# Attention slots: token scale ahead of the affine passes, the first square in its own slot, three GpSimd operations behind a square

## The diff under test

Three things move. On DVE, `token_scale(p - 2)` stands ahead of `affine_residual(p - 1)`, and its last four small operations become two (f1 = max(m, 1e-5) / 127, then its reciprocal). On POOL, the operations on the sum come ahead of the wait for the square, and one of those behind it is merged away: six operations become five, three of them behind the square. On ACT, the first square of a tile is done in the slot of its residual, ahead of the older tile's normalisation instead of behind it, and `quantize` comes ahead of both squares.

```diff
--- before.py
+++ after.py
@@ -353,17 +353,16 @@
                                 in_=x_fm[si, dc * 128:(dc + 1) * 128, :]).then_inc(xT_ld[si], 16)
 
             def layer_stats(p, o, sums_ev, sq_ev, done_ev):
-                g.wait_ge(sq_ev, p + 1)
-                g.tensor_scalar(out=L(p, o + 2), in0=L(p, o + 1), scalar1=1.0 / D, scalar2=EPS,
-                                op0=ALU.mult, op1=ALU.add)
                 g.wait_ge(sums_ev, p + 1)
                 g.tensor_scalar(out=L(p, o + 3), in0=L(p, o), scalar1=-1.0 / D, scalar2=None,
                                 op0=ALU.mult)
                 g.drain()
-                g.tensor_tensor(out=L(p, o + 4), in0=L(p, o + 3), in1=L(p, o + 3), op=ALU.mult)
+                g.tensor_scalar(out=L(p, o + 4), in0=L(p, o + 3), scalar1=L(p, o + 3), scalar2=EPS,
+                                op0=ALU.mult, op1=ALU.subtract)
                 g.drain()
-                g.tensor_tensor(out=L(p, o + 5), in0=L(p, o + 2), in1=L(p, o + 4),
-                                op=ALU.subtract)
+                g.wait_ge(sq_ev, p + 1)
+                g.tensor_scalar(out=L(p, o + 5), in0=L(p, o + 1), scalar1=1.0 / D,
+                                scalar2=L(p, o + 4), op0=ALU.mult, op1=ALU.subtract)
                 g.drain()
                 g.tensor_tensor(out=L(p, o + 6), in0=L(p, o + 5), in1=mhalfA[:], op=ALU.pow)
                 g.drain()
@@ -565,14 +564,11 @@
                 v.wait_ge(x1_ev, p + 1)
                 v.reduce_max(out=Q(p, 0), in_=wtile(p), axis=AX.X, apply_absolute_value=True)
                 v.drain()
-                v.tensor_scalar(out=Q(p, 1), in0=Q(p, 0), scalar1=1e-5, scalar2=None, op0=ALU.max)
-                v.drain()
-                v.reciprocal(out=Q(p, 2), in_=Q(p, 1))
-                v.drain()
-                v.tensor_scalar(out=Q(p, 3), in0=Q(p, 2), scalar1=127.0, scalar2=None,
-                                op0=ALU.mult).then_inc(qs_ev, 1)
-                v.wait_ge(qs_ev, p + 1)
-                v.reciprocal(out=f1cols[:, p:p + 1], in_=Q(p, 3)).then_inc(f1c_ev, 1)
+                v.tensor_scalar(out=f1cols[:, p:p + 1], in0=Q(p, 0), scalar1=1e-5,
+                                scalar2=1.0 / 127.0, op0=ALU.max, op1=ALU.mult
+                                ).then_inc(f1c_ev, 1)
+                v.wait_ge(f1c_ev, p + 1)
+                v.reciprocal(out=Q(p, 3), in_=f1cols[:, p:p + 1]).then_inc(qs_ev, 1)
 
             v.wait_ge(const_ld, 64)
             v.tensor_copy(out=identb[:], in_=identf[:]).then_inc(idb_ev, 1)
@@ -618,10 +614,10 @@
                                  axis=AX.X).then_inc(tot_ev, 1)
                 if 0 <= p < NTK and p % 4 == 0:
                     factors(p)
+                if 0 <= p - 2 < NTK:
+                    token_scale(p - 2)
                 if 0 <= p - 1 < NTK:
                     affine_residual(p - 1)
-                if 0 <= p - 2 < NTK:
-                    token_scale(p - 2)
                 if 0 <= p < NTK:
                     attn_residual(p)
                 if j == JM:
@@ -730,8 +726,6 @@
                 evict_g(0, ec)
             for j in range(NTK + LAG + 4):
                 p = j - LAG
-                if 0 <= p - 1 < NTK:
-                    square(p - 1, 1, 1, h1_ev, sq1_ev)
                 if j < NTK:
                     exps(j)
                     if j // 4 + 1 < 8:
@@ -746,10 +740,12 @@
                         abs_sum(u)
                 for i in tern_pieces(j):
                     tern_sign(i)
+                if 0 <= p - 2 < NTK:
+                    quantize(p - 2)
                 if 0 <= p - 1 < NTK:
                     square(p - 1, 11, 0, h2_ev, sq2_ev)
-                if 0 <= p - 2 < NTK:
-                    quantize(p - 2)
+                if 0 <= p < NTK:
+                    square(p, 1, 1, h1_ev, sq1_ev)
                 if 0 <= p - 1 < NTK:
                     normalize(p - 1)
             sc.wait_ge(f1T_mm, 1)
```

## What the kernel has to compute

```python
def _layernorm(x, axis=-1, eps=1e-5):
    m = jnp.mean(x, axis=axis, keepdims=True)
    v = jnp.var(x, axis=axis, keepdims=True)
    return (x - m) / jnp.sqrt(v + eps)
...
    att = jax.nn.softmax(jnp.einsum('bqd,bkd->bqk', q, k) * scaling, axis=-1)
    y = jnp.einsum('bqk,bvd->bqd', att, v)
    y = jnp.einsum('bqd,ed->bqe', y, w_fc) + b_fc
    h = x + y
    mu = jnp.mean(h, axis=-1, keepdims=True)
    var = jnp.var(h, axis=-1, keepdims=True)
    return (h - mu) * jax.lax.rsqrt(var + LN_EPS) * gamma + beta
...
    def act_quant(x):
        scale = 127.0 / jnp.clip(jnp.max(jnp.abs(x), axis=-1, keepdims=True), 1e-05)
        return jnp.clip(jnp.round(x * scale), -128, 127) / scale
...
    x = _layernorm(x + _L0_attn_ref(x, ...), axis=-1)
    x = _layernorm(x + _L0_ffn_ref(x, ...), axis=-1)
```

## Where the time went without the edit

| | before |
|---|---|
| time, median of 3 | 1767.85 us |
| lowest, highest | 1765.24, 1767.97 us |
| the profiled execution | 1771.36 us, span 1769.8 us |
| PE busy | 1434.1 us (81%) |
| DVE busy | 1306.8 us (74%) |
| ACT busy | 1073.4 us (61%) |
| POOL busy | 298.2 us (17%) |
| first and last normalisation (L701) start | 212.5 and 675.8 us |
| first matmul of the feed-forward stage (L914) | 700.06 us |

### Profiler output for the unedited kernel

One profiled execution on the slowest core, in us unless ns is written; L12 is line 12 of the kernel. 1 busy time (PEld: TensorE's weight loads), 2 busy tenths in 40 slices (PEclk: granted clock), 3 DMA queues, 4 the chain that ended last, 5 costly groups with the idle time before them and its releaser, 6 DMA issues.

```text
span 1769.8 us, 27460 instructions; the slowest of 8 cores (1754.3 to 1769.8 us)
## 1 busy us (share of the span) xinstructions
PE 1434.1 (81%) x8364; PEld 822.7 (46%) x8364; DVE 1306.8 (74%) x1915; ACT 1073.4 (61%) x1547; POOL 298.2 (17%) x645
## 2 busy tenths in 40 slices
PE   2879987787776202787999999999989989989987
PEld 0332333333332101564665665655755756746633
DVE  0351688888888763886997997987978978979951
ACT  0450476677777644655676766757756857757752
POOL 3000133334333341000101101100110111111021
PEclk9999899999998655998999999999999999999999
DMA  9976365735455656000021011101101111100111
GB/s 161 207 228 215 121 214 201 238 132 214 179 214 178 185 184 215 3 1 32 1 80 48 25 56 49 49 33 48 49 32 48 49 43 37 49 25 25 49 48 60
DMA packets 65843, 178.09 MB, mean 101 GB/s; under 512 B 4608, under 2 KB 29472, under 8 KB 61600
## 3 DMA queue, kind: packets, MB, share of 16 engines
q1 hardware_dynamic: 61216, 163.75, 27.0%
q0 software_dynamic: 4480, 12.58, 4.4%
HBM read 146.94 MB, written 41.96 MB: 107 GB/s over the span
## 4 chain that ended last, share of the span: by engine, by line
PE 24%; DVE 14%; issue 10%; ACT 10%; POOLq 1%; DVEq 1%; ACTq 0%; DMA 0%; POOL 0%; SPq 0%
PE psy L939 16%; PE psp L914 6%; ACT ab L1188 4%; DVE vb L1045 4%; DVE ub L1029 3%; ACT vb L1173 3%; DVE mx L1058 2%; DVE vb L1038 2%; DVE rb L1102 2%; ACT hb L1181 1%; PE psy L925 1%; PE psy L989 1%; DVE hb L1091 1%; ACT rb L1220 1%; ACT hq L1204 0%
## 5 line engine op out<-in xcount | busy, mean ns | idle before, releaser
L914 PE MATMUL psp<-xqF,tw 128*128 128x258 bf16 x4096 | 502.2, 274 | 34.0 <-DMA xqF<-xqs 17.3
L939 PE MATMUL psy<-tw,hq 128*128 128x512 fp8e4 x2048 | 496.2, 386 | 9.3 <-ACT hq L1204 9.3
L914 PEld LDWEIGHTS psp<-xqF,tw 128*128 128x128 fp8e4 x4096 | 397.2, 97 | 149.5 <-issue 46.7
L1173 ACT ACTIVATE vb<-ub,cbcol,cws 128x512 f32<-128x512 f32 x256 | 207.9, 812 | 235.8 <-DVE ub L1029 235.1
L402 PE MATMUL psp<-xT,GT 128*128 128x512 bf16 x1024 | 255.8, 414 | 79.1 <-ACT junk L684 52.0
L939 PEld LDWEIGHTS psy<-tw,hq 128*128 128x128 f16 x2048 | 202.4, 99 | 223.1 <-issue 34.9
L1029 DVE TENSOR_TENSOR ub<-psp,f1bc 128x516 f32<-128x516 f32 x256 | 177.5, 693 | 89.7 <-PE psp L914 89.7
L402 PEld LDWEIGHTS psp<-xT,GT 128*128 128x128 bf16 x1024 | 105.3, 105 | 221.9 <-issue 125.6
L1038 DVE SCALAR_TENSOR_TENSOR vb<-ub,cws,vb 128x512 f32<-128x512 f32 x256 | 192.0, 750 | 8.0 <-ACT vb L1173 6.7
L1045 DVE SCALAR_TENSOR_TENSOR vb<-ub,cws,vb 128x512 f32<-128x512 f32 x256 | 191.1, 747 | 0.9
L1058 DVE TENSOR_TENSOR mx<-ab,mx 128x512 f32<-128x512 f32 x248 | 171.0, 689 | 25.5 <-ACT ab L1188 25.4
(11 more groups left out here) (116 smaller groups left out, 1343.5 us busy)
## 6 DMA issues: line engine op xcount, KB each, us to landing
sta<-w1T SPq DMA_DIRECT2D x24, 1024.0 KB, 6.4
sta<-w2T SPq DMA_DIRECT2D x24, 1024.0 KB, 6.5
xt<-x_tm SPq DMA_DIRECT2D x32, 512.0 KB, 5.2
x1s<-wt SPq DMA_DIRECT2D x32, 512.0 KB, 2.9
rb<-x1s SPq DMA_DIRECT2D x32, 512.0 KB, 3.2
y<-rb SPq DMA_DIRECT2D x32, 512.0 KB, 2.7
xT<-x_fm POOLq DMA_DIRECT2D x16, 512.0 KB, 54.5
stb<-w1T SPq DMA_DIRECT2D x8, 1024.0 KB, 9.6
```

The lines of the kernel that those rows point to most:

```text
L914: mm = t.matmul(psp[n % 2][:, a * 512:a * 512 + UW], tw1[:, dc * H + c * 128:dc * H + c * 128 + 128], xqF[:, base:base + UW], start=(dc == ...
L939: return t.matmul(bank[:], hq[:, c * TT + sq * 128:c * TT + sq * 128 + 128], tw2[:, c * D + h * DH:c * D + (h + 1) * DH], start=False, sto ...
L1173: sc.activation(out=vb2(n), in_=ub2(n, 1, HW2), func=AF.Identity, scale=cwk(c, 1), bias=cbcol[:, c:c + 1]).then_inc(tap_ev, 1)
```

## Timing with the edit

Run time went down by 2.4%.

The changed kernel takes 1724.44 us (median; 1720.59 to 1726.08) against 1767.85 us before in the same comparison: a ratio of 0.9756, with a 95% interval of 0.9731 to 0.978. That is 43.4 us, 2.4% faster. Some executions of these kernels are slower, at a lower granted clock on some of the cores; times here are medians of the others, and the ratios compare only those.

The account below looks back on a forecast made before the run. A loop through ACT, POOL and DVE bounds the attention slots; once opened, DVE itself does. Gains of 25 us (15 slots), 6 us (earlier) and 17 us (last) make 48 us: 1768 - 48 = 1720 us, range 1700 to 1741 us.

Parts of the forecast that it names:

- a loop through three engines: Attention stage: normalisation, ACT's first square, POOL, affine passes, second square, POOL again set the slot of 15.5 us; the change opens it.
- the place of the first square: ACT in attention: first square ahead of the normalisation makes statistics ready early, so DVE's wait for POOL at L555 should go.
- Slots with ternary weights and scores: 15 attention slots: 27.3 us of waiting plus 0.45 us of work each, 34 us at most; 25 us kept.
- Earlier slots: About 12 earlier attention slots: DVE already nearly full, only 0.45 us of work each won, 6 us together.
- Slots behind the last scores: Some six attention slots after the last scores lose 5.19 us each to POOL, 31 us at most; 17 us kept.
- The weight buffers: Slots behind the last scores: refilling two weight buffers, one of two reasons for keeping 17 of 31 us.
- The way to a slower kernel: ACT waits in order for the residual; scores start 1.06 us later in each of 32 slots: 1802 us; slower, chance 0.03.
- The step that was incomplete: DVE, absolute maximum to residual (2.25 us): two small operations with their gaps go, about 0.45 us a slot.

## Looking back

### Why the prediction was right, and what in it was off

**The main cause.** Attention goes through slots, in each of which every engine does its share for some tile. In the kernel before, a loop through three engines set the length of a slot: normalisation, first square of the next tile behind it on ScalarE, GpSimd's statistics, VectorE's affine passes, second square, GpSimd again, next normalisation. No engine was full (VectorE 82% busy over 15 slots of one core, 183.8 of 225.0 us). The change opened that loop: over these 15 slots, with ternary weights and scores, VectorE had waited 27.5 us for GpSimd at the affine passes, and afterwards 0 us. The kernel went from 1767.9 to 1724.4 us, and the 31 attention slots, not the feed-forward stage, hold the gain: -8.0, -23.2 and -14.1 us in the stretches of 11, 15 and 5 slots, means over the 8 cores. The cause is shown by single changes to the kernel before: with the first square alone moved ahead of the normalisation it took 0.9829 of the time, and the wait for GpSimd in those slots fell from 27.5 to 7.0 us; with GpSimd's chains alone shortened it took 0.9824, and the wait fell to 6.1 us. They relieve the same loop and don't add: the product of the two would be 0.966, and both together, without VectorE's part (the token scale ahead of the affine passes, two small operations less), measured 0.9778, with no wait for GpSimd left in those slots. The prediction named the place of the first square as what opens the loop and gave GpSimd's shorter chains no gain of their own. That held: with GpSimd's six operations put back into the changed kernel it took 0.9771, against 0.9756 for the whole change, within the noise. But the square's place isn't needed either: in the changed kernel with only ScalarE's order put back VectorE waited 1.6 us for GpSimd in these slots.

**Slots with ternary weights and scores: right.** The prediction took 27.3 us of waiting and 0.45 us of work a slot, 34 us at most, and kept 25 because weight pieces and scores would come late. Measured: 23.2 us. The reasons held too: VectorE waited afterwards 10.5 us for weight pieces and 4.1 us for scores on core 6. Their size was a guess and came out by luck: 14.6 us came back where 9 us had been set aside, and the two small operations were worth more than thought, 0.61 us a slot (2.25 to 1.64 us) and not 0.45. The slot of 15.5 us that the prediction quoted was a long one, the mean was 15.0 us. On core 6 27.5 + 15 x 0.61 - 14.6 = 22.1 us against 19.9 measured (224.8 to 204.9 us), so the accounts close within about 2 us.

**Earlier slots: somewhat undersized.** The prediction gave 6 us, from shorter work alone. Measured: 8.0 us over 11 slots. VectorE did wait for GpSimd there as well, 7.3 us on core 6 before and none after, while its waits for the pieces of the absolute sums grew from 5.2 to 9.7 us.

**Slots behind the last scores: oversized.** The prediction counted six slots of 5.19 us, 31 us at most, and kept 17. Measured: 14.1 us over the five slots between the last six normalisations. The 5.19 us was the longest such wait: the five slots of core 6 held 22.0 us (1.91, 5.19, 4.87, 5.19 and 4.87). Half of that came back as the wait that the prediction named: the token scale of a tile now stands so early that it waits for its normalisation, 11.8 us on core 6. The weight buffers, its other reason, were a small one there (1.6 us).

**The way to a slower kernel: didn't happen.** The prediction priced an ACT that waits in order for the residual, with exponentials and scores one square later in each slot, at 1802 us. With the square alone moved the kernel took 0.9829 of the time, so that wait cost nothing that showed. It is rather the old place that delays the scores: in the changed kernel with ACT's order put back (0.984), the square stood between the normalisation and the exponentials, which began 4.0 us behind the residual pass instead of 3.0 us, and VectorE's wait for scores was 10.3 us instead of 4.1 us over the 15 slots.

**The step that was incomplete: what VectorE's part does.** The prediction counted it as 0.45 us of less work in each slot, won only once the loop is open; before the single runs I still expected no gain from it alone. Alone it took 0.9903 of the time, with 12.5 us of that in the 15 slots. The reason lies in GpSimd's chain behind the second square, and what the rows show there looks like contention. GpSimd's operations on one column take longer while VectorE runs a pass with two inputs in SBUF (a power 1.62 us, against 0.57 us beside a reduction from PSUM), and the new order takes the residual pass out of their way: GpSimd was busy 68.8 us instead of 85.9 us with the same 181 instructions. On core 6 the slot shrank from 14.99 to 14.14 us, and of the links of the loop only one changed, from the second square to the next normalisation: 4.23 to 3.40 us, which is all of it. VectorE's wait for GpSimd fell from 27.5 to 8.0 us as well, but the affine passes began no sooner (3.27 and 3.25 us behind the first square), since other work and other waits filled that time. The Trainium skill, page "SBUF — State Buffer", section "SBUF: two separate sides", says that VectorE and GpSimd share a port pair as an exclusive lock, held for a whole instruction, which a VectorE operation takes if it has two inputs in SBUF (against a GpSimd operation that reads SBUF) or runs in a two-port mode. The durations of the power agree with it; no run here changed the operands of a pass by themselves, and none parted the new order from the two operations that are gone.

So the forecast of 1720 us against 1724.4 measured had the main mechanism and the largest term right, and missed what VectorE's order does to GpSimd; the miss of 4 us is the net of a term for the last slots that was 3 us too large, one for the 15 slots that was 2 us too large, one for the early slots that was 2 us too small, and the spread of the slowest core.

### What to carry to other kernels

When no engine is full, follow one tile through the engines until the chain comes back to the engine it left: if every link starts when the one before ends, the sum of the links is the slot, and any link that is taken out or shortened pays until the fullest engine's own work sets the slot. Several ways to relieve one loop don't add; here either of two brought about 30 us of the 43 us by itself. Before crediting a reordering with the wait that it removes, look for what the same order moves elsewhere: a wait can come back one consumer later, and small operations of GpSimd can come out from beside long VectorE passes.

### What the runs showed that I had not expected

VectorE's part alone (the token scale ahead of the affine passes, two small operations less) was worth 17 us (0.9903), though the loop was still closed. In the other direction, it wasn't worth anything measurable on top of GpSimd's shorter chains: those alone 0.9824 (0.9798 to 0.985), with VectorE's part 0.984 (0.9823 to 0.9857). VectorE's wait for scores was 4.4 us in the 15 slots of core 6 with the first and 10.3 us with the second.

A GpSimd operation on 128 x 1 elements is no fixed cost: the power took 0.57 us, 1.62 us beside one two-input pass, and 2.44 us where that pass was followed by the scaling of a weight piece (start 613.82 us in the kernel before, core 3):

```profile
613.73 1.28 DVE L548 SCALAR_TENSOR_TENSOR wt<-yb,fac,wt 128x1024 f32<-128x1024 f32 x1
613.82 2.44 POOL L368 TENSOR_TENSOR lnc<-lnc,mhalfA 128x1 f32<-128x1 f32 x1
...
614.94 1.28 DVE L513 TENSOR_SCALAR sta<-sta,wqcols 128x2048 f32<-128x2048 f32 x1
```

TensorE's granted clock over the 15 slots of core 6 rose from 0.87 to 0.91 of full speed with the same tiles to do, while its busy time fell from 163.9 to 159.1 us; the stretch is shorter by 20 us, so it stood idle for 46 instead of 61 us in it. Both clocks are means over two levels, 2.4 GHz (1.00) and 1.2 GHz (0.50): before, 536 to 539 us on core 6 show 0.50, after three microseconds in which TensorE had been busy for 0.46 us. The clock isn't the cause of the gain: in the kernel before VectorE waited for no scores in these slots of core 6, so getting them sooner would have shortened nothing there.
